# Batch-innermost walks around a windowed LSTM, and its steps in half-batch blocks of 512 columns

## The diff under test

In three walks (the second relu, its low part, the gather) the token and batch loops are swapped, so that the innermost run is 8 sequences and no longer 64 tokens. The LSTM is cut into halves of the batch: 66 steps of 512 (or 448) columns, unrolled, in a fixed order that interleaves passes. A name such as 3A0.1 is pass 3, half A, unit 0, step 1. The two banks of a gate now hold two successive steps. GpSimd no longer takes part in the steps: VectorE computes the input product and every low part. GpSimd makes all of `w_hi` and `w_lo`.

In the hunks of the helpers, VectorE and TensorE below, the removed lines are left out; the kernel above has them.

```diff
@@ -37,11 +37,45 @@
 N_ROWS = 3
+HALF = NB // 2
+UC = 8 * HALF
 UNIT_W = {1: 8, 2: 8, 3: 7, 4: 8}
-UNITS = {p: (T // p) // UNIT_W[p] for p in UNIT_W}
-UC = 8 * NB
+SLOTS = 3
+STATE = {1: (0,) * 8, 2: (0, 1, 0, 1), 3: (2, 0, 1), 4: (2, 0)}
+STEP_ORDER = """
+1A0.0 1A1.0 1A2.0 1A3.0 2A0.0 1A4.0 2A0.1 2A1.0 1A5.0 2A1.1 1A6.0 2A2.0 1A7.0 2A2.1 2A3.0 1B0.0 2A3.1
+3A0.0 1B1.0 3A1.0 3A0.1 1B2.0 3A1.1 2B0.0 3A0.2 1B3.0 3A2.0 3A1.2 2B0.1 1B4.0 3A2.1 4A0.0 2B1.0 3A2.2
+1B5.0 4A0.1 2B1.1 4A1.0 1B6.0 4A0.2 2B2.0 4A1.1 1B7.0 4A0.3 2B2.1 2B3.0 4A1.2 3B0.0 2B3.1 4A1.3
+3B1.0 3B0.1 3B1.1 3B2.0 3B0.2 3B1.2 3B2.1 4B0.0 3B2.2 4B0.1 4B1.0 4B0.2 4B1.1 4B0.3 4B1.2 4B1.3
+"""
+def step_of(name):
+    return int(name[0]), int(name[4]), "AB".index(name[1]), int(name[2])
+STEPS = [step_of(name) for name in STEP_ORDER.split()]
+ORDINAL = {step: n for n, step in enumerate(STEPS)}
+FORGETS = [sum(j > 0 for _, j, _, _ in STEPS[:n]) for n in range(len(STEPS) + 1)]
+def input_from(p, j, half, u):
+    least = 0
+    for w in range(u * UNIT_W[p], (u + 1) * UNIT_W[p]):
+        pos = w * p + j
+        q = max((q for q in range(1, p) if pos % q == q - 1 and pos < T // q * q), default=0)
+        if q:
+            least = max(least, ORDINAL[q, q - 1, half, pos // q // UNIT_W[q]] + 1)
+    return least
+def forgets_of_bank(n):
+    return max((FORGETS[m] + 1 for m in range(n % 2, n, 2) if STEPS[m][1] > 0), default=0)
 LATE_PE = ((0, "back"), (1, "l2_turn"), (2, "neigh2"), (4, "scores"), (1, "neigh1"), (6, "turn_probs"),
...
@@ -138,11 +172,11 @@
             late = sb("late", [P, 15, 2, GC], scope=zone)
             (GATHERED, L2_H, L2_HT, L2_N1, L2_R, L2_N2, L3_H, L3_HT, L3_WH, L3_TERMS, L3_Z, L3_L, L3_P, L3_PN,
              L3_PT) = range(15)
-        gates = sb("gates", [P, 6, UC])
-        cell = sb("cell", [P, 3, UC])
-        ig = sb("ig", [P, UC])
-        s_hi = sb("s_hi", [P, 3, UC], F32R)
-        s_lo = sb("s_lo", [P, 3, UC], F32R)
+        gates = sb("gates", [P, 2, 5, UC])
+        ig = sb("ig", [P, 2, UC])
+        cell = sb("cell", [P, 2 * SLOTS, UC])
+        s_hi = sb("s_hi", [P, 2 * SLOTS, UC], F32R)
+        s_lo = sb("s_lo", [P, 2 * SLOTS, UC], F32R)
         PS = ctx.enter_context(nc.psum_tensor("PS", [P, 8, GC], F32))
...
@@ -200,65 +234,32 @@
             sp.wait_ge(x_out, 16 * NG)
+        def windows(h, p, j, half, u):
+            v = h[:, 0:(T // p) * p, half * HALF:(half + 1) * HALF].rearrange("q (w p) b -> q w p b", p=p)
+            return v[:, u * UNIT_W[p]:(u + 1) * UNIT_W[p], j, :]
+        def width(p):
+            return UNIT_W[p] * HALF
+        def state(p, half, u):
+            return half * SLOTS + STATE[p][u]
+        def hidden(n, p):
+            return gates[:, n % 2, 4, 0:width(p)].rearrange("q (w b) -> q w b", b=HALF)
+        def new_hidden(h, kept, p, j, half, u):
             if j == p - 1:
+                return windows(h, p, j, half, u)
+            return kept[:, state(p, half, u), 0:width(p)].rearrange("q (w b) -> q w b", b=HALF)
+        def bank(gate, n, p):
+            return PS[:, 2 * gate + n % 2, 0:width(p)]
         def two(stage):
...
@@ -337,40 +338,19 @@
             pool.wait_ge(s("l0_h"), NG)
             each_group([(0, norm_params("l1"))])
             pool.wait_ge(lstm_in, 16)
-            nc.gpsimd.tensor_copy(w_hi[:, 0], raw_w[:, 0]).then_inc(s("w_hi0_ready"), 1)
-            pool.wait_ge(s("w_hi0_ready"), 1)
             for p in range(PASSES):
-                if p > 0:
-                    pool.wait_ge(s("w_hi_ready"), p)
+                nc.gpsimd.tensor_copy(w_hi[:, p], raw_w[:, p]).then_inc(s("w_hi_ready"), 1)
+                pool.wait_ge(s("w_hi_ready"), p + 1)
                 nc.gpsimd.tensor_tensor(w_lo[:, p], raw_w[:, p], w_hi[:, p].bitcast(F32),
                                         ALU.subtract).then_inc(s("w_lo_ready"), 1)
-            pool.wait_ge(s("w_lo_ready"), PASSES)
-            def lstm_step(p, j, u, su, n, nf):
-                w = UNIT_W[p]
-                if j > 0:
-                    pool.wait_ge(s("g_done"), n + 1)
-                    pool.wait_ge(s("i_done"), n + 1)
-                    past(pool, s("c_ready"), n * 2)
-                    nc.gpsimd.tensor_tensor(ig[:, 0:w * NB], gates[:, GATE_I, 0:w * NB], gates[:, GATE_G, 0:w * NB],
-                                            ALU.mult).then_inc(s("ig_done"), 1)
-                else:
-                    for half, (w0, nw) in enumerate(halves(w)):
-                        hidden_low_part(pool, nc.gpsimd, p, j, u, su, n, half, w0, nw)
-            lstm_order(pool, lstm_step)
             def gather(g, par):
                 past(pool, s("l1b_t"), g - 1)
-                dst = late[:, GATHERED, par, :].rearrange("p (b t) -> p b t", t=T)
-                src_hi, src_lo = (h[:, :, bass.ds(g * GB, GB)].rearrange("p t b -> p b t").bitcast(F32)
-                                  for h in (h_hi, h_lo))
+                dst = late[:, GATHERED, par, :].rearrange("p (b t) -> p t b", t=T)
+                src_hi, src_lo = (h[:, :, bass.ds(g * GB, GB)].bitcast(F32) for h in (h_hi, h_lo))
                 nc.gpsimd.tensor_tensor(dst, src_hi, src_lo, ALU.add).then_inc(s("l1b_z"), 1)
-            pool.wait_ge(s("h_ready"), 2 * lstm_steps())
+            pool.wait_ge(s("h_ready"), len(STEPS))
             def add_half_input(g, par):
...
@@ -454,8 +434,8 @@
             def relu2(g, par):
                 act.wait_ge(s("l1_agg2"), g + 1)
-                src = PS[:, 6 + par, :].rearrange("p (b t) -> p b t", t=T)
-                dst = h_hi[:, :, bass.ds(g * GB, GB)].rearrange("p t b -> p b t")
+                src = PS[:, 6 + par, :].rearrange("p (b t) -> p t b", t=T)
+                dst = h_hi[:, :, bass.ds(g * GB, GB)]
                 nc.scalar.activation(dst, src, ACT.Relu).then_inc(s("l1_hi"), 1)
             each_group([
...
@@ -468,29 +448,21 @@
             act.wait_ge(s("l1_lo"), NG)
-            def lstm_step(p, j, u, su, n, nf):
-                w = UNIT_W[p] * NB
+            for n, (p, j, half, u) in enumerate(STEPS):
+                w, par = width(p), n % 2
+                past(act, s("c_ready"), n - 1)
+                past(act, s("hf_done"), n - 1)
                 for gate, name, func in ((GATE_G, "g", ACT.Tanh), (GATE_I, "i", ACT.Sigmoid),
                                          (GATE_F, "f", ACT.Sigmoid), (GATE_O, "o", ACT.Sigmoid)):
-                    m = n
-                    if gate == GATE_F:
-                        if j == 0:
-                            continue
-                        m = nf
-                    act.wait_ge(s(name + "_mm"), m + 1)
-                    past(act, s({"g": "c_ready", "i": "c_ready", "f": "fc_done", "o": "hf_done"}[name]), m * 2)
+                    if gate == GATE_F and j == 0:
+                        continue
+                    act.wait_ge(s(name + "_mm"), (FORGETS[n] if gate == GATE_F else n) + 1)
                     col = (p - 1) * 4 + gate
-                    nc.scalar.activation(gates[:, gate, 0:w], slot(gate)[:, 0:w], func,
+                    nc.scalar.activation(gates[:, par, gate, 0:w], bank(gate, n, p), func,
                                          bias=gate_bias[:, col:col + 1]).then_inc(s(name + "_done"), 1)
-                for half, (w0, nw) in enumerate(halves(UNIT_W[p])):
-                    cols = slice(w0 * NB, (w0 + nw) * NB)
-                    act.wait_ge(s("c_ready"), n * 2 + (half + 1))
-                    nc.scalar.activation(gates[:, 4, cols], cell[:, su, cols], ACT.Tanh).then_inc(s("tc_done"), 1)
-            lstm_order(act, lstm_step)
+                act.wait_ge(s("c_ready"), n + 1)
+                c = cell[:, state(p, half, u), 0:w] if p > 1 else ig[:, par, 0:w]
+                nc.scalar.activation(gates[:, par, 4, 0:w], c, ACT.Tanh).then_inc(s("tc_done"), 1)
             def conv1_out(g, par):
...
@@ -671,8 +643,8 @@
             def low_part(g, par):
                 dve.wait_ge(s("l1_hi"), g + 1)
-                src = PS[:, 6 + par, :].rearrange("p (b t) -> p b t", t=T)
-                hi, lo = (h[:, :, bass.ds(g * GB, GB)].rearrange("p t b -> p b t") for h in (h_hi, h_lo))
+                src = PS[:, 6 + par, :].rearrange("p (b t) -> p t b", t=T)
+                hi, lo = (h[:, :, bass.ds(g * GB, GB)] for h in (h_hi, h_lo))
                 nc.vector.scalar_tensor_tensor(lo, src, 0.0, hi.bitcast(F32), ALU.max,
                                                ALU.subtract).then_inc(s("l1_lo"), 1)
...
@@ -684,56 +656,35 @@
                 (4, add_bg1)])
             dve.wait_ge(s("l1_lo"), NG)
+            for n, (p, j, half, u) in enumerate(STEPS):
+                w, par = width(p), n % 2
+                gate_i, gate_f, gate_g, gate_o, tanh_c = (gates[:, par, k, 0:w] for k in range(5))
+                c = cell[:, state(p, half, u), 0:w] if p > 1 else ig[:, par, 0:w]
+                if n == ORDINAL[2, 0, 0, 0]:
+                    dve.wait_ge(s("w_lo_ready"), PASSES)
```

(113 more changed lines are left out.)

## The program it belongs to

```python
h = relu(einsum('ts,bsh->bth', adj, x @ Wg0 + bg0))
h = relu(einsum('ts,bsh->bth', adj, h @ Wg1 + bg1))
for p in range(1, 5):                      # windows of p tokens
    nw = T // p
    wins = h[:, :nw * p, :].reshape(B * nw, p, H)
    last = lstm_last(Wih[p-1], Whh[p-1], bih[p-1], bhh[p-1], wins)
    h = h.at[:, arange(nw) * p + p - 1, :].set(last.reshape(B, nw, H))
# one step: g = x_t @ Wih.T + h @ Whh.T + bias; i, f, gg, o = split(g)
#           c = sigmoid(f) * c + sigmoid(i) * tanh(gg); h = sigmoid(o) * tanh(c)
```

## The kernel as it stood

| what | value |
|---|---|
| time, median of 3 runs | 643.92 us |
| profiled execution: its own time, and its span | 644.44 us, 642.5 us |
| busy over the span: TensorE, VectorE, ScalarE, GpSimd | 565.8, 453.2, 433.3, 301.6 us |
| window 150 to 190 us: TensorE, VectorE, ScalarE busy | 36.67, 35.17, 31.57 of 40 us |
| window 200 to 250 us (first pass): TensorE, VectorE busy | 41.09, 45.85 of 50 us |
| window 190 to 200 us: TensorE matmuls | 38 |
| first gather begins; it and the next ones on the chain | 455.52 us; 478.74, 487.19, 496.17 us |
| one gather; one plain GpSimd add of the same size (L378) | 1,988 ns; 1,272 ns |

### One profiled run, no edit

How to read it: one execution, slowest core, us unless ns; L and a number is a source line. 1 busy time by engine, 2 the same in 40 slices (tenths; PEclk the granted TensorE clock), 3 DMA queues, 4 the chain that set the end, 5 groups by cost and what they waited for, 6 DMA issues and landing times.

```text
span 642.5 us, 10255 instructions
## 1 busy us (share of the span) xinstructions
PE 565.8 (88%) x2970; PEld 440.3 (69%) x2970; DVE 453.2 (71%) x1109; ACT 433.3 (67%) x807; POOL 301.6 (47%) x386
## 2 busy tenths in 40 slices
PE   3998695999977789998999979998299999999995
PEld 2544232688865568787788868887177788888874
DVE  4674677699879997777775575575536777777675
ACT  4999583899947775656645564546157877787764
POOL 4551001443435555151612223212559899998753
PEclk9999797899989999999999989999679999999999
DMA  7200000000300000000000000000000000000001
GB/s 250 83 2 1 1 1 0 2 1 0 134 0 0 0 2 0 1 1 2 0 0 0 1 0 1 1 0 0 1 1 1 2 36 16 34 35 18 35 34 65
DMA packets 5690, 12.13 MB, mean 19 GB/s; under 512 B 1040, under 2 KB 1296, under 8 KB 5520
## 3 DMA queue, kind: packets, MB, share of 16 engines
q1 hardware_dynamic: 4752, 10.49, 4.6%
q10 hardware_dynamic: 896, 1.14, 0.6%
HBM read 7.43 MB, written 4.19 MB: 18 GB/s over the span
## 4 chain that ended last, share of the span: by engine, by line
PE 40%; POOL 7%; issue 4%; DVE 4%; ACT 3%; DVEq 0%; POOLq 0%; ACTq 0%
PE PS L911 23%; PE PS L802 7%; PE PS L809 3%; POOL norm L307 2%; PE PS L950 2%; PE PS L1001 2%; PE PS L965 1%; POOL late L371 1%; PE PS L986 1%; POOL late L392 1%; POOL X L378 1%; ACT gates L485 1%; POOL ig L357 1%; DVE gates L718 1%; ACT late L511 1%
## 5 line engine op out<-in xcount | busy, mean ns | idle before, releaser
L485 ACT ACTIVATE gates<-PS,gate_bias 128x1024 f32<-128x1024 f32 (+1 forms) x115 | 121.3, 1082 | 62.1 <-PE PS L911 60.5
L911 PE MATMUL PS<-h_hi,w_hi 128*128 (+1 forms) x230 | 90.8, 395 | 20.9 <-ACT gates L485 15.2
L911 PE MATMUL PS<-h_hi,w_lo 128*128 (+1 forms) x230 | 89.4, 389 | 0.0
L911 PE MATMUL PS<-h_lo,w_hi 128*128 (+1 forms) x230 | 89.4, 389 | 0.0
L357 POOL TENSOR_TENSOR ig<-gates 128x1024 f32<-128x1024 f32 (+1 forms) x16 | 36.8, 2298 | 105.1 <-ACT gates L485 102.2
L307 POOL TENSOR_TENSOR norm<-var_eps,half_neg 128x4 f32<-128x4 f32 x64 | 66.5, 1039 | 21.8 <-ACT st L280 14.2
L707 DVE TENSOR_TENSOR cell<-cell,gates 128x512 f32 (+2 forms) x32 | 33.4, 1082 | 59.1 <-ACT gates L485 59.1
L491 ACT ACTIVATE gates<-cell 128x512 f32 (+1 forms) x66 | 39.5, 616 | 46.2 <-DVE cell L712 27.1
L802 PE MATMUL PS<-mats,late 128*128 128x128 f32 x512 | 67.9, 278 | 1.1 <-ACT late L417 1.1
L802 PEld LDWEIGHTS PS<-mats,late 128*128 128x128 f32 x512 | 63.6, 194 | 6.8 <-issue 3.6
L911 PEld LDWEIGHTS PS<-h_hi,w_hi 128*128 128x128 f32 x230 | 43.9, 191 | 34.9 <-issue 22.2
(11 more groups left out here) (130 smaller groups left out, 1224.2 us busy)
## 6 DMA issues: line engine op xcount, KB each, us to landing
X<-in_x SPq DMA_DIRECT2D x16, 256.0 KB, 4.0
out<-X SPq DMA_DIRECT2D x16, 256.0 KB, 2.0
raw_w<-in_lstm SPq DMA_DIRECT2D x1, 2048.0 KB, 8.0
mats<-in_mats ACTq DMA_DIRECT2D x1, 768.0 KB, 8.4
rows<-in_rows ACTq DMA_DIRECT2D x1, 192.0 KB, 6.5
mats<-in_mats ACTq DMA_DIRECT2D x1, 64.0 KB, 3.4
A<-in_adj ACTq DMA_DIRECT2D x2, 16.0 KB, 3.7
AT<-in_adjt ACTq DMA_DIRECT2D x2, 16.0 KB, 3.8
```

The source lines that it names most:

```text
L485: nc.scalar.activation(gates[:, gate, 0:w], slot(gate)[:, 0:w], func, bias=gate_bias[:, col:col + 1]).then_inc(s(name + "_done"), 1)
L911: last = mm(out, wt[:, p - 1, gate + (4 if hidden else 0), :], rhs, start=k == 0 and not hidden, stop=k == 2 and (hidden or j == 0))
```

## Measured

New time over old: 0.9769, so faster.

The kernel after takes 629.65 us (median of 4 runs, 628.61 to 630.43) against 644.16 us before; the ratio is 0.9769, with a 95% interval of 0.9755 to 0.9784. The profiled span falls from 642.5 to 628.6 us. By the traces that is 3.7 us in front of the LSTM (its first matmul starts at 182.4 us, not at 186.1), 8.0 us in it (261.45 against 269.4 us) and 2.25 us behind it (184.75 against 187.0 us).

What follows compares the result with a forecast made beforehand. The prediction took VectorE's in-order chain to replace TensorE as the LSTM's bound, at 278 us: 643.9 + 13 (LSTM) - 5 (low part and second relu) - 3 (gather) = 649 us, range 634 to 662.

Steps and rivals of the forecast that it cites:

- VectorE binds the new LSTM: In the new LSTM, VectorE's program-order chain, waiting for each half step's tanh, replaces TensorE as limit, summing to 270 us.
- The length of that chain: VectorE in the LSTM: 34 first steps at 3.5 us, 32 later at 4.9, 270 us; 278 with fill and end.
- The LSTM before: The old kernel's LSTM was put at some 265 us, from about 190 us to the first gather at 455.5 us.
- TensorE idles, and yet the LSTM gains: In the new LSTM: TensorE will idle; at most 40 us of waiting can go, yet 13 us more expected.
- TensorE's price: LSTM matmuls: 0.217 us each, from 46 in 10.00 us; a later step takes TensorE 5.2 us.
- The walks: Low part and second relu save about 5 us over 16 groups; the gather 3 us over four copies.
- The way to the other side that was named: VectorE free of GpSimd contention: half steps nearer 3.2 and 4.6 us, walks fully gained, about 632 us; faster overall 0.30.

## Looking back

### Why the prediction of 649 us was wrong

The kernel was forecast to become 5 us slower; it became 14.5 us faster, because the half steps of different passes, in interleaved order, cost about 9 us less than in order of the passes (6.0 us of it inside the LSTM by the traces), and the batch-innermost walks give about 6. With the walks alone the kernel took 638.67 us. With the same half steps in order of the passes, and all else as in the kernel after, it took 638.50 us. With the interleaved order it takes 629.65 us.

- **VectorE binds the new LSTM: right up to the last five half steps.** The forecast said that the in-order chain on VectorE, with its wait for tanh in each half step, would replace TensorE as the limit. With one idle multiply of 0.60 us added to each of the 66 half steps, nearly all that start before 415.6 us of the kernel after grew by the whole 0.60 us (3.25 to 3.85, 4.65 to 5.25), and the LSTM by 39.1 us. From 415.6 us to its end at 443.85 us the order has no first steps left: five later steps follow each other, wait for late gates and take 4.82 to 7.29 us.
- **The length of that chain: mis-sized, and this is the step that failed.** It was put at 3.5 us for a window's first step (no forget gate, no hidden product) and 4.9 for a later one, 270 us in all and 278 with fill and end. The LSTM took 261.45 us. The trace after has 3.25 and 4.65 us (2.96 and 4.23 to 4.45 with 448 columns), which sums to 253.8 us for the 66 half steps; 2.5 us of fill and 5.1 us of waits at the end make up the rest, close to the 8 us that were put for them. So the chain was 16 us shorter than forecast. About 13.5 us of this are hops between dependent instructions, read from a step inside a loop: 0.12 us twice between multiply, cast and subtraction, and 0.87 us around the tanh. After, they are 0.04, 0.03 and 0.77 us, 0.27 us less in a step. The other 2.6 us are a slip in the sum: 34 steps of 3.52 us and 32 of 4.93, the 18 of the three-step windows an eighth cheaper, make 267 us and not 270. Unrolling the old kernel, with nothing else changed, brought its hops from 0.12 to 0.04 and from 0.87 to 0.74 us. The trace before could have told it: the first step of the old LSTM stands outside the loops, and there the multiply ends at 195.56 + 0.68 = 196.24 us and the cast starts at 196.27. Timeline of VectorE before the change:

```profile
195.56 0.68 DVE L718 TENSOR_TENSOR gates<-gates 128x512 f32<-128x512 f32 x1
196.27 0.43 DVE L723 CAST h_hi<-gates 128x512 fp32r<-128x512 f32 x1
```

- **The LSTM before: too short in the sum.** It was put at 265 us from about 190 us; its first matmul starts at 186.1 us, so it is 269.4 us. These 4.4 us and the 16.5 us between 278 and 261.45 turn the forecast of 13 us lost into the 8 us that were gained.
- **TensorE idles, and yet the LSTM gains: only half seen.** TensorE was busy 243.5 of 269.4 us before and is busy 241.8 of 261.45 after: of the 8 us gained, 6.2 are idle time that went (25.9 to 19.7 us). Before, it idled 10.3 us in 50 us of the first pass, where VectorE was busy for 47.66, 3.5 and 3.3 us in two stops between passes, and 7.4 us at the end. Busy time of the kernel before in these four stretches (us, then TensorE, its weight loads, VectorE, ScalarE, GpSimd):

```profile
196.00:246.00 50.00, 39.71 (x165) 30.25 (x165) 47.66 (x56) 38.82 (x46) 28.30 (x18) 1.00 0.00 0
293.99:310.37 16.38, 12.86 (x60) 10.50 (x59) 14.13 (x21) 12.23 (x16) 5.33 (x4) 1.00 0.00 1
366.96:376.83 9.87, 6.53 (x30) 5.19 (x29) 6.70 (x11) 7.08 (x8) 2.13 (x1) 1.00 0.01 2
445.44:455.50 10.06, 2.68 (x12) 1.88 (x10) 6.72 (x10) 4.58 (x5) 2.38 (x1) 0.87 0.00 1
```

  The new order puts first steps, long on VectorE (3.25 us), beside later steps, long on TensorE, so that neither kind waits for long. With the same half steps in order of the passes TensorE was busy for 40.5 of 52.6 us in the first pass, and in the passes behind it VectorE waited for gates: later steps of pass 4 took 5.44 us, not 4.65. Such waits came to 11.1 us in that order against 5.1 interleaved, which is the whole 6.0 us between the two LSTMs (267.46 and 261.45 us).
- **TensorE's price: too low, without effect on the sum.** A product was put at 0.217 us from 46 in a window of 10.00 us, which counts matmuls cut by its edges. The kernel after has 12 products in 2.72 us, 0.227 each, so a later step takes TensorE 5.44 us and not 5.2.
- **The walks: right in mechanism, near in size.** Forecast were 5 us ahead of the LSTM and 3 behind. The LSTM starts 3.7 us earlier, and the part behind it is 2.25 us shorter. With the walks alone the gain is about 6 us, of which 1.8 us lie in an LSTM that was not changed and whose TensorE time fell by 1.9 us for the same matmuls. The second relu fell from 1,061 to 597 ns and its low part from 1,286 to 670. The gather fell from 1,988 to 1,280 ns; what that brings to the end stays open between 0.5 us (walks alone) and 2.25 us (the whole change), since the granted clock of the last 40 us differed, 0.93 and 0.99. The Trainium skill, on the page "GPSIMD Engine Reference" (Performance pitfalls for Q7 kernels), counts about half as much again for SBUF reads whose step exceeds 8 bytes. Here the innermost read step went from 512 to 4 bytes and the gather's time was 1.55 times the later one, so the trace agrees; the step of its writes grew from 4 to 256 bytes in the same edit, and the two were not tested apart.
- **The way to the other side that was named: its sizes came true, its reason did not.** The forecast said that half steps of 3.2 and 4.6 us would give about 632 us, from VectorE being free of contention. The multiplies it added up were already plain ones (0.69 us); the hops made the difference. Contention is real all the same: with the low part of the first steps back on GpSimd the kernel took 636.65 us, and a multiply that takes 0.69 us alone took 1.78 us beside it.

### What to carry to other kernels

Price a chain of dependent small operations from a stretch that is coded as the new one will be: hops read inside a loop were 0.27 us a step too long for unrolled code, and 66 steps made about 13.5 us of that. When an engine's in-order chain and TensorE each bind in different phases, try interleaving the phases before shortening either; here the order of the half steps was worth 6 us in the LSTM and about 9 in the whole kernel, and the other parts of the new LSTM together nothing without it. To learn what binds a stage, add a known cost to the suspect and see whether all of it comes back, step by step: a total can agree by chance where the end of the stage is bound by something else.

### What the runs showed of the hardware that was not expected

- The wait from the output multiply to the cast, and from a cast to the subtraction behind it, cost 0.12 us inside a loop and 0.03 to 0.04 us in the same kernel unrolled. Not every such wait is that short in unrolled code: from the forget multiply to the addition it is 0.11 us in the kernel after (205.04 + 0.69 = 205.73 to 205.84 us). The addition waits for two semaphores and the cast for one; whether that is the cause was not tested.
- Reading PSUM with a step of 256 bytes innermost and writing runs of eight fp32 is as fast as plain work on ScalarE (597 ns for 512 columns) and VectorE (670 ns); reading PSUM contiguously and writing at 512-byte steps was not (1,061 and 1,286 ns; VectorE's also read the high part at these steps).
- With the low part of the first steps back on GpSimd, a VectorE multiply of two SBUF operands that began 0.53 us after a GpSimd subtraction ended 0.55 us after that one (337.42 + 1.78 against 336.89 + 1.76 us). The subtraction itself began 0.08 us after another such multiply and took 1.76 us, where others of the same run took 1.29 and 1.30. The Trainium skill, on the page "SBUF — State Buffer" (Summary: rules for kernel authors), says that the second of two such instructions to issue is blocked until the first has finished; the trace agrees.
